# The values product of an attention kernel, split over the two column halves of TensorE

**Profiler page.** How to read it: one execution, slowest core, us unless ns; L and a number is a source line. 1 busy time by engine, 2 the same in 40 slices (tenths; PEclk the granted TensorE clock), 3 DMA queues, 4 the chain that set the end, 5 groups by cost and what they waited for, 6 DMA issues and landing times.

```text
span 924.1 us, 14262 instructions
## 1 busy us (share of the span) xinstructions
PE 824.9 (89%) x3922; PEld 541.9 (59%) x3922; DVE 475.6 (51%) x976; ACT 501.8 (54%) x942; POOL 168.2 (18%) x123
## 2 busy tenths in 40 slices
PE   3759898998989899898979999898999989898995
PEld 3536565665656565665646566564756656565663
DVE  6785454555455455555535545554554454455532
ACT  2505556383655647465554746555474756557452
POOL 1101222121122212012221201222221122222101
PEclk9958899999999999999999999999999999999998
DMA  4260614315161522416161241616133161613303
GB/s 132 83 140 30 139 36 106 61 35 114 35 139 35 117 51 53 97 32 139 36 133 35 59 93 32 139 35 137 37 69 74 32 139 35 139 35 83 76 10 97
DMA packets 39873, 71.59 MB, mean 77 GB/s; under 512 B 6507, under 2 KB 25835, under 8 KB 39820
## 3 DMA queue, kind: packets, MB, share of 16 engines
q1 hardware_dynamic: 33164, 66.19, 31.8%
q0 software_dynamic: 6144, 4.72, 3.3%
q10 hardware_dynamic: 512, 0.13, 0.1%
HBM read 14.37 MB, written 5.65 MB: 22 GB/s over the span
## 4 chain that ended last, share of the span: by engine, by line
PE 69%; DMA 10%; SPq 8%; DVE 4%; ACT 3%; issue 3%; ACTq 1%; DVEq 0%
PE AV L563 23%; PE SM L444 9%; DMA KM<-qk_hi 8%; PE ST L461 7%; PE ST L462 6%; PE XB L391 6%; SPq L286 5%; SPq L285 4%; PE XB L362 3%; PE XB L364 3%; PE XB L363 3%; PE SM L447 2%; ACT qk_hi L670 2%; PE XB L481 2%; PE ST L464 1%
## 5 line engine op out<-in xcount | busy, mean ns | idle before, releaser
L781 ACT ACTIVATE probs<-ST 128x512 f32<-128x512 f32 (+3 forms) x384 | 185.7, 486 | 279.9 <-PE ST L464 167.1
L563 PE MATMUL AV<-probs,v 128*128 128x512 f32 (+3 forms) x768 | 332.8, 516 | 0.0
L444 PE MATMUL SM<-KM,QM 96*128 96x512 f32 (+3 forms) x384 | 194.2, 510 | 35.7 <-DMA KM<-qk_hi 34.1
L461 PE MATMUL ST<-cross 128*128 128x512 f32 (+3 forms) x384 | 199.5, 519 | 0.0
L897 DVE TENSOR_REDUCE row_max_halves<-SM 128x1 f32<-128x512 f32 (+3 forms) x256 | 143.8, 588 | 85.9 <-PE SM L444 65.9
L563 PEld LDWEIGHTS AV<-probs,v 128*128 128x128 f32 x768 | 132.4, 198 | 10.3 <-issue 0.5
L462 PE MATMUL ST<-QM,KM 97*128 97x512 f32 (+3 forms) x384 | 136.0, 354 | 0.0
L1131 POOL TENSOR_TENSOR qk_sq<-qk,qk_hi 128x1024 f32<-128x1024 f32 x32 | 75.5, 2360 | 277.0 <-ACT qk_hi L670 275.0
L897 DVE TENSOR_REDUCE row_max<-SM 128x1 f32<-128x128 f32 (+3 forms) x128 | 62.6, 491 | 118.5 <-PE SM L447 118.0
L444 PEld LDWEIGHTS SM<-KM,QM 96*128 96x128 f32 x384 | 77.6, 202 | 72.3 <-issue 44.1
L1154 POOL DMA_INDIRECT residual_and_experts<-expert_rows,slot_token_pair x32 | 51.4, 1608 | 366.7 <-DVE expert_rows L935 327.8
(11 more groups left out here) (127 smaller groups left out, 1078.6 us busy)
## 6 DMA issues: line engine op xcount, KB each, us to landing
cross<-qk_hi SPq DMA_DIRECT2D x64, 256.0 KB, 5.0
cross<-qk_sq SPq DMA_DIRECT2D x64, 256.0 KB, 6.2
QM<-qk_hi SPq DMA_DIRECT2D x32, 256.0 KB, 4.5
KM<-qk_hi SPq DMA_DIRECT2D x32, 256.0 KB, 5.0
w_raw<-in_w SPq DMA_DIRECT2D x17, 192.0 KB, 2.6
w_gate_up<-in_gup SPq DMA_DIRECT2D x16, 192.0 KB, 2.9
w_down<-in_dwn SPq DMA_DIRECT2D x16, 96.0 KB, 2.9
token_table<-attn_out_T SPq DMA_DIRECT2D x1, 1280.0 KB, 6.0
```

The costliest lines, as they stand in the source:

```text
L444: last = mm(o, QM[b][0:MROW, a, ib * P:(ib + 1) * P], KM[b][0:MROW, a, j0:j0 + w], start=True, stop=not diag)
L461: mm(o, KX[b][:, a, keys], QX[b][:, a, q0:q0 + w], start=True, stop=False)
L563: mm(o, V[b][:, jb, a, :], PR[:, k % 4, 0:w], start=(jb == 0), stop=(jb == 4 * c + 3)).then_inc(S["pv_done"], 1)
L781: fn(PR[:, i % 4, 0:w], ST[:, i % 2, 0:w], ACT.Exp).then_inc(S["probs_ready"], 1)
```

**Timings so far.**

| | before |
|---|---|
| median of 3 runs | 927.83 us |
| profiled execution | 925.95 us, span 924.1 us |
| PE busy | 824.9 us (89%), 3922 instructions |
| PEld (weight load) busy | 541.9 us (59%), 3922 instructions |
| DVE busy | 475.6 us (51%) |
| ACT busy | 501.8 us (54%) |
| POOL busy | 168.2 us (18%) |
| mean granted TensorE clock | 0.957 of full speed |

**Task.**

```python
xn = _layernorm(x)
q, k = _rmsnorm(xn @ Wq, q_rms_w), _rmsnorm(xn @ Wk, k_rms_w)   # per head
v = xn @ Wv
gate = softplus(einsum('bthd,hd->bht', k, u_n) / sqrt(D))
bias = -dist * omega_eff * gate                # causal, -inf above the diagonal
scores = einsum('bihd,bjhd->bhij', q, k) * scale + bias
attn = softmax(scores, axis=-1)
y = einsum('bhij,bjhd->bihd', attn, v).reshape(B, T, H * D)
out = x + y @ Wproj + experts(xn)              # top 8 of 32, silu(gate) * up, down
```

**Change tried.**

`V` keeps only the 64 columns of values per head; a tile `ones_columns` of 128 x 64 holds the ones. Each values matmul becomes two, one after the other in the program: the values to rows 0 to 63 of `AV`, the ones to rows 64 to 127, both with the same chunk of probabilities as the moving operand. The second signals `pv_done`. The ones are set once by GpSimd, in one memset in place of two larger ones, and VectorE's copy of the values writes a tile without gaps.

```diff
-        V = [sb(f"v{i}", [P, TB, 2, P]) for i in range(2)]
+        V = [sb(f"v{i}", [P, TB, 2, D]) for i in range(2)]
+        ones_col = sb("ones_columns", [P, D])
...
-                o = AV[:, q0:q0 + w]
                 pe.wait_ge(S["probs_ready"], NC * n + k + 1)
-                mm(o, V[b][:, jb, a, :], PR[:, k % 4, 0:w], start=(jb == 0), stop=(jb == 4 * c + 3)
+                mm(AV[0:D, q0:q0 + w], V[b][:, jb, a, :], PR[:, k % 4, 0:w], start=(jb == 0), stop=(jb == 4 * c + 3))
+                mm(AV[D:2 * D, q0:q0 + w], ones_col[:, :], PR[:, k % 4, 0:w], start=(jb == 0), stop=(jb == 4 * c + 3)
                    ).then_inc(S["pv_done"], 1)
...
-                    v.tensor_copy(V[pb][:, 4 * c:4 * c + 4, :, 0:D], o.rearrange("p (j a d) -> p j a d", j=4, a=2)
+                    v.tensor_copy(V[pb][:, 4 * c:4 * c + 4, :, :], o.rearrange("p (j a d) -> p j a d", j=4, a=2)
...
-            for b in range(2):
-                last = g_.memset(V[b][:, :, :, D:2 * D], 1.0)
-            last.then_inc(S["v_ones"], 1)
+            g_.memset(ones_col[:, :], 1.0).then_inc(S["v_ones"], 1)
```

**Effect.** Change in run time: +9.6%.

The changed kernel takes 1013.54 us, the median of four runs (1012.13 to 1018.29); the kernel before took 926.65 us over four runs (923.51 to 927.9). The ratio is 1.0961, with a 95% interval of 1.0934 to 1.0988: slower by 9.6%. The profiled execution after took 1012.13 us.

A forecast was written before the change was run, and what follows sets the result against it. The prediction took PE to bound the kernel where the change acts. It summed 927.83 + 125 for a third pass time - 24 hidden to about 1028 us, 8 times in 10 between 935 and 1145.

The forecast's parts named there:

- TensorE bounds the kernel around the values product: At the values product, PE was said to bound the kernel: busy 89% of the span, 69% of the last chain.
- One product holds PE for two passes: Each float32 values matmul leaves two records; the pair at 512 columns takes about 0.87 us, the whole values product about 250 us.
- three pass times stand in place of two: In the values product, only the values' second pass overlaps the ones' first, adding 125 us.
- About 24 us hidden in the wait for KM: PE waits 34.1 us for the transfer of KM; 24 us of the added time was to be hidden there.
- The rival of no change: In the values product, all passes of the two halves overlap and time stays at 928 us; within 0.3% had chance 0.08.

**Why the time landed near the forecast, by another mechanism.**

The main cause of the 87 us is the passage between shapes of the array, 381 times in and out (384 products, of which the last four follow each other). The neighbours of a values product are matmuls on the full array, the two new matmuls take 64 columns each, on one half or the other. Each time PE changes over, neither a weight load nor a matmul starts for a while: on the way in the next record comes 0.16 us after a mask record in place of 0.07 us, and on the way out it comes 0.21 us after a pass of 128 columns, which between two such passes takes 0.11 us. From the record ahead of a product to the record behind its successor that is 0.28 us more at a product of 128 columns and 0.34 us at one of 512, and over all products that no wait interrupts a median of 0.33 us at 128 columns and 0.29 us at 512. It makes 115.2 us more of PE's busy time, 0.30 us for each of the 381 passages.

It shows in four ways. With the values half left out and the ones half alone the kernel still took 1011.88 us, against 1013.54 with both. With two products issued back to back, so half the passages, the split cost 50.7 us (1000.14 against 949.48 us for full-width products in the same order) in place of 87. With 96 stationary columns on the full array the kernel took 917.31 us, beside 925.86 for the kernel before. And a matmul with 8 stationary columns in the kernel before has its weights loaded 0.43 us ahead, with the next record 0.12 us behind it. The Trainium skill, TensorEngine Tiling (Array Packing), Key Properties, says that a change of the tiling mode drains TensorE; the trace agrees that the change costs time, 0.30 us for one way in and out.

- **TensorE bounds the kernel around the values product, so added time there counts: right.** PE was 69% of the last chain and is 73%; of 115.2 us more busy time 86.2 us reached the span.
- **One product holds PE for two passes, 0.87 us at 512 columns: right for the passes themselves.** Where products of 512 columns follow each other, in the split kernel with two products in a group, the passes start 0.43 us apart (494.40, 494.83, 495.26 us). Alone between full-array matmuls a product of the changed kernel holds PE longer: its passes start at 488.83 and 489.31 us and the next record at 489.84, 1.01 us in all, with a part of the price of the passage in it.
- **The halves can stream side by side, but the values' two passes go first, so that three pass times stand in place of two, 125 us more: wrong, and this is the step that failed.** The passes run as two pairs, the first pass of the values with the first of the ones and then the second with the second, with starts 0.01 us apart. The second stream costs nothing that could be measured: 1.7 us between the kernel with both halves and that with the ones alone. The Trainium skill, TensorEngine Tiling (Array Packing), Key Properties, says that different tiles load weights and run matmuls in parallel; the trace agrees, with loads of the two halves within 0.01 us of each other.
- **A price for changing the shape of the array: missing from the sum.** It took the place of the 125 us, with 115 us, which is why 1028 us came near 1013.54 us. By the prediction's mechanism the time would have gone with the number of columns, and halving the passages would have saved nothing; leaving out one half would have brought back most of it. That the totals agree was luck and is no support for that mechanism. (The terms add up to 1029 us, 927.83 + 125 - 24, and not to 1028.)
- **About 24 us hidden in the wait for KM: near in size, wrong in place.** PE's idle time fell by 29.0 us, but the wait for the transfer of KM gave only 5.7 us of it (34.1 to 28.4). The wait for the bias rows from VectorE gave 19.4 us (25.3 to 5.9); that the slower products ahead of it gave VectorE time was argued, not tried.
- **The rival of no change, full overlap of the halves: its premise held and its time did not.** Overlap was full, and the passages still cost 87 us.

A part of the 115 us may be clock, and the 0.30 us for each passage include it. The mean granted clock went from 0.957 of full speed to 0.947. The share not granted, times the span, is 0.043 x 924.1 = 39.7 us before and 0.053 x 1010.3 = 53.5 us after, 14 us more by this estimate. It is not shown that the time follows this sum: among the four runs of the kernel with two full-width products back to back, the one with the lowest mean clock, 0.926, was the fastest (943.66 us). In both kernels the granted clock is at its lower level, 1.2 GHz, for a short stretch behind the wait for KM. These windows cover one such stretch, first of the kernel before, where the wait ends at 427.12 us, and then of the changed kernel, where it ends at 459.00 us (the columns: length, PE busy and its records, the granted clock, the share of the DMA engines, GB/s):

```profile
427.00:432.00 5.00, 4.88 (x15) 0.66 1.01 203
```

```profile
459.00:466.00 7.00, 7.00 (x21) 0.53 0.73 145
```

By the same sum 1.7 us are not granted in the first and 3.3 us in the second. Why the stretch is longer in the changed kernel was not tried.

**What to carry to other kernels.**

Two matmuls on the two column halves of the array do run at once, here in float32, so a split costs no streaming time; but every change between full-array and half-array matmuls costs a fixed time, here about 0.30 us in and out. A matmul with few stationary columns is not yet a half-array matmul: those with 96 and with 8 columns paid nothing here. Split only where several half-array matmuls follow each other, and count the changes of shape rather than the columns: a group of two products paid once. A total that comes out near a forecast says little of its mechanism; look at the starts of the records, and halve the thing that is thought to cost.

**What the runs showed that was not expected.**

- The two passes of a float32 matmul are not bound together: those of two successive matmuls on different halves interleave (488.83, 488.84, 489.31, 489.32 us).
- Two full-width products issued back to back at every second step, the second of them one chunk earlier than before, make the kernel slower by 2.6% (949.48 us). In the profiled execution PE is busy for 847.3 us, 22.4 more than before, and its idle time is 948.7 - 847.3 = 101.4 us, 2 us more. The mean granted clock was 0.942 there, against 0.957; by the sum used above the share not granted is 0.058 x 948.7 = 55.0 us, 15 us more than before, but the fastest of the four runs had the lowest clock, so the cause stays open.
- With 96 stationary columns in place of 128 the kernel is 0.9% faster (917.31 us). The product's PE records fell from 332.8 to 324.2 us and its weight loads from 132.4 to 110.7 us, while the columns streamed are the same. Whether the shorter loads bring the gain was not tried.
